# Output projection of a Mamba-2 style block: high-part matmuls of a chunk first, low-part matmuls last

### Which function is being tuned?

```python
yg = y.reshape(b, l, G, GROUP_SIZE)              # G = 8, GROUP_SIZE = 1024
var = jnp.mean(yg * yg, axis=-1, keepdims=True)
y = (yg * jax.lax.rsqrt(var + EPS)).reshape(b, l, DIN) * norm_w
return y @ out_proj_w.T                          # 8192 -> 512
...
x = _layernorm(x + mixer(x))
x = _layernorm(x + ffn(x))
```

### Which lines change?

In `out_chunk` and `out_last` the 8 matmuls with `y_lo` are taken out of the loop over tiles and put behind the 16 with `y_hi`. The waits for `y_lo` move with them, between the two loops. In `out_last` the two small matmuls of the squares stood after twelve matmuls (`k == TPG // 2`), and now stand after the sixth pair, again after twelve. Number, shapes and operands of the matmuls stay. `out_part`, which makes part of chunks 0 and 1 of the last group, is not touched.

```diff
@@ out_chunk
                 if c == 0:
                     e.wait_ge(yhi_early, done(g + 1))
-                    e.wait_ge(ylo_early, done(g + 1))
                 for k in range(TPG):
                     if k == (TPG - 1 if c == 0 else 0):
                         e.wait_ge(yhi_ok, done(q + 1))
-                        e.wait_ge(ylo_ok, done(q + 1))
                     e.matmul(po[:, r, :], y_hi[:, r, k, :], wo_hi[:, k, :], start=(k == 0), stop=False)
                     e.matmul(po[:, r, :], y_hi[:, r, k, :], wo_lo[:, k, :], start=False, stop=False)
+                if c == 0:
+                    e.wait_ge(ylo_early, done(g + 1))
+                e.wait_ge(ylo_ok, done(q + 1))
+                for k in range(TPG):
                     mm = e.matmul(po[:, r, :], y_lo[:, r, k, :], wo_hi[:, k, :], start=False, stop=(k == TPG - 1))
                 mm.then_inc(pe_out, 1)
@@ out_last
                 e.wait_ge(yhi_ok, done(q + 1))
-                e.wait_ge(ylo_ok, done(q + 1))
                 for k in range(TPG):
-                    if k == TPG // 2:
+                    e.matmul(po[:, r, :], hi[:, k, :], wo_hi[:, k, :], start=(k == 0), stop=False)
+                    e.matmul(po[:, r, :], hi[:, k, :], wo_lo[:, k, :], start=False, stop=False)
+                    if k == 5:
                         s = 0 if c == 2 else c - 1
                         if s >= 2:
                             e.wait_ge(ms_ok, done(q - c + s - 1))
                         squares(q - c + s, s % 2)
-                    e.matmul(po[:, r, :], hi[:, k, :], wo_hi[:, k, :], start=(k == 0), stop=False)
-                    e.matmul(po[:, r, :], hi[:, k, :], wo_lo[:, k, :], start=False, stop=False)
+                e.wait_ge(ylo_ok, done(q + 1))
+                for k in range(TPG):
                     mm = e.matmul(po[:, r, :], lo[:, k, :], wo_hi[:, k, :], start=False, stop=(k == TPG - 1))
                 mm.then_inc(pe_out, 1)
```

### Where does the old version spend its time?

How to read it: one execution, slowest core, us unless ns; L and a number is a source line. 1 busy time by engine, 2 the same in 40 slices (tenths; PEclk the granted TensorE clock), 3 DMA queues, 4 the chain that set the end, 5 groups by cost and what they waited for, 6 DMA issues and landing times.

```text
span 1772.0 us, 33150 instructions
## 1 busy us (share of the span) xinstructions
PE 1746.6 (99%) x10359; PEld 1472.4 (83%) x10359; DVE 1343.4 (76%) x1619; ACT 1137.1 (64%) x2138; POOL 719.8 (41%) x713
## 2 busy tenths in 40 slices
PE   7999999999999999999999999999999999999998
PEld 6888888888888888888888888888888888778877
DVE  7788868886888778886888688877888688874444
ACT  4788648873788468863887378746886388542221
POOL 1465226531555136522653155513552265443310
PEclk9999999999999999999999999999999999999999
DMA  5333113311232023311331023202331133112301
GB/s 172 102 115 106 38 53 107 121 63 36 83 124 101 6 77 118 102 40 53 107 117 66 30 88 124 101 6 73 122 101 41 47 113 105 60 35 77 83 17 41
DMA packets 58056, 140.43 MB, mean 79 GB/s; under 512 B 7120, under 2 KB 18672, under 8 KB 49840
## 3 DMA queue, kind: packets, MB, share of 16 engines
q1 hardware_dynamic: 58032, 140.13, 23.7%
HBM read 137.49 MB, written 2.62 MB: 79 GB/s over the span
## 4 chain that ended last, share of the span: by engine, by line
PE 88%; DVE 7%; issue 3%; ACT 1%; POOL 1%; DMA 0%; DVEq 0%; ACTq 0%; POOLq 0%
PE pz L449 8%; PE pz L451 8%; PE pz L450 8%; PE px L449 8%; PE px L451 7%; PE px L450 7%; PE pd L531 7%; PE pd L554 5%; PE pd L555 5%; PE pd L556 5%; PE pw L541 5%; PE pw L520 5%; PE pw L511 3%; PE pd L812 1%; PE pd L813 1%
## 5 line engine op out<-in xcount | busy, mean ns | idle before, releaser
L885 ACT ACTIVATE L<-Ab,a_col 128x128 f32<-128x128 f32 x1024 | 306.9, 388 | 10.1 <-POOL a_col L1635 5.8
L1170 DVE SCALAR_TENSOR_TENSOR u<-px,convx,u 128x1022 f32<-128x1022 f32 (+2 forms) x213 | 272.5, 1279 | 25.8 <-DVE u L1170 9.8
L449 PE MATMUL pz<-hT_hi,wz_hi 128*128 128x512 f32 (+1 forms) x664 | 271.1, 408 | 0.0
L449 PE MATMUL px<-hT_hi,wx_hi 128*128 128x512 f32 (+1 forms) x656 | 262.2, 400 | 0.9 <-POOL wx_lo L1659 0.5
L451 PE MATMUL pz<-hT_hi,wz_lo 128*128 128x512 f32 (+1 forms) x664 | 259.8, 391 | 0.0
L450 PE MATMUL pz<-hT_lo,wz_hi 128*128 128x512 f32 (+1 forms) x664 | 259.5, 391 | 0.0
L451 PE MATMUL px<-hT_hi,wx_lo 128*128 128x512 f32 (+1 forms) x656 | 255.9, 390 | 0.0
L450 PE MATMUL px<-hT_lo,wx_hi 128*128 128x512 f32 (+1 forms) x656 | 255.7, 390 | 0.0
L1206 DVE TENSOR_TENSOR L<-L,G 128x1024 f32<-128x1024 f32 x128 | 166.9, 1343 | 89.9 <-ACT L L897 89.9
L310 POOL TENSOR_TENSOR xsd<-xs,w_st 128x384 f32<-128x384 f32 x126 | 102.0, 831 | 252.8 <-DVE xs L1212 252.8
L554 PE MATMUL pd<-wo_hi,y_hi 128*128 128x512 f32 x448 | 178.8, 399 | 1.5 <-DVE y_lo L1285 1.5
(11 more groups left out here) (202 smaller groups left out, 3700.4 us busy)
## 6 DMA issues: line engine op xcount, KB each, us to landing
Ab<-acum_scr SPq DMA_DIRECT2D x64, 1024.0 KB, 4.7
wx_raw<-in_wpair SPq DMA_DIRECT2D x73, 256.0 KB, 3.0
wz_raw<-in_wpair SPq DMA_DIRECT2D x73, 256.0 KB, 3.1
wo_raw<-in_wo SPq DMA_DIRECT2D x64, 256.0 KB, 2.6
wx_raw<-in_w1T SPq DMA_DIRECT2D x10, 256.0 KB, 2.9
wz_raw<-in_w3T SPq DMA_DIRECT2D x10, 256.0 KB, 2.9
wo_raw<-in_w2T SPq DMA_DIRECT2D x10, 256.0 KB, 3.0
y<-in_hT SPq DMA_DIRECT2D x4, 512.0 KB, 6.5
```

The costliest lines, as they stand in the source:

```text
L449: e.matmul(ps[0:rows, b, :], w_hi[:, k, 0:rows], hT_hi[:, k, t], start=(k == 0), stop=False)
L885: a = e.activation(L[:, h, c, :], Ab[:, h, c * P:(c + 1) * P], ACT.Relu, bias=a_col[:, c, h:h + 1], scale=-1.0)
L1170: e.scalar_tensor_tensor(u3[:, :, back:LEN], ps[:, :, 0:LEN - back], w(TAPS - 1 - back), u3[:, :, back:LEN], ALU.mult, ALU.add).then_inc(s ...
```

### How fast was the old version?

| | |
|---|---|
| time, median of 3 runs | 1774.4 us (1774.08 to 1774.58) |
| the profiled execution's own time | 1773.76 us |
| its span in the trace | 1772.0 us |
| TensorE matmuls | 1746.6 us busy, 99% of the span, 10359 matmuls |
| VectorE | 1343.4 us, 76% |
| ScalarE | 1137.1 us, 64% |
| GpSimd | 719.8 us, 41% |
| `y_hi*wo_hi` in `out_chunk`, L554 | 448 matmuls, 178.8 us, mean 399 ns, idle before them 1.5 us |
| `y_hi*wo_lo` in `out_chunk`, L555 | 448 matmuls, 174.8 us, mean 390 ns, idle 0.0 us |
| `y_lo*wo_hi` in `out_chunk`, L556 | 448 matmuls, 174.4 us, mean 389 ns, idle 0.0 us |

### What was predicted before the run?

TensorE, busy for 99% of the span in the output chunks and last to end, was taken to set the time. Closing seven gaps of 0.36 us gives 1774.4 - 2.5 = 1771.9 us, range 1770.6 to 1774.2.

### Did it help?

New time over old: 0.9986, so close to no change.

| | before | after |
|---|---|---|
| time, median of 22 runs each | 1774.32 us (1773.71 to 1776.28) | 1771.64 us (1771.08 to 1772.73) |
| span of the profiled execution | 1772.0 us | 1769.8 us |
| TensorE busy | 1746.6 us | 1746.1 us |

The ratio is 0.9986, 95% interval 0.998 to 0.9992: the change saves 2.7 us in the medians, 0.14% by the ratio. That lies in the predicted range, close to the predicted 1771.9 us. The busy time of TensorE hardly moves, so the gain is idle time.

What follows compares the result with a forecast made beforehand.

Steps and rivals of the forecast that it cites:

- Size of the wait: Between the squares of chunk 0 and chunk 1: 0.49 us against 0.13 us elsewhere, so 0.36 us lost, seven times.
- Lateness of `y_lo` as the cause: At chunk 1 of each looped group: y_lo, computed from 194.35 to 195.57, holds the start until 195.72, costing 0.36 us.
- All of the gain at chunk 1: In the seven looped groups: the gap before chunk 1 closes, 7 x 0.36 = 2.5 us, all on the chain.
- The sum: Whole kernel: 1774.4 - 2.5 = 1771.9 us, 0.14% less.
- No new wait at the last tile of chunk 0: Chunk 0: last tile reached after 14 matmuls, not 21, at 193.0; its y_hi is ready at 190.74, so no wait.
- Nothing from the last group: In `out_last`: no chunk waits for y_lo, and the squares stand behind twelve matmuls as before.
- No gap by the wait in the middle of a chunk: Between y_hi and y_lo matmuls: the even 0.227 us in chunk 0 across a satisfied wait speaks against a new gap.
- The strongest way to a slower kernel: Mid-chunk wait breaks weight loads: 0.1 us in 62 chunks, 6.2 us less 2.5, 1778.1 us; slower by over 0.2%: 0.07.

### Why the time was predicted rightly, and the step that was too short

The main cause: TensorE, the engine that ends last, started chunk 1 of each of the seven looped groups 0.36 us late because it waited at the chunk's start for a `y_lo` that is only needed by eight of the 24 matmuls. The change lets the sixteen others go first. The groups became 0.35 us shorter (192.24 to 191.89 us), 7 x 0.35 = 2.5 us, and the time fell from 1774.32 to 1771.64 us.

- **Size of the wait.** The prediction took it from the starts of two rows, the squares and the next matmul: 0.49 us where `y_lo` is late, 0.13 us where it isn't, so 0.36 us, seven times. Right: after the change the step is 0.13 us. The list of waits would have given only 0.2 us each, 1.5 us in all, as it counts idle time from the modelled end of the row before.
- **Lateness of `y_lo` as the cause.** Right. With the matmuls in the new order and the waits left where they were, the kernel took 1774.23 us and kept the 0.49 us. With `y_lo` of chunk 1 made 1.43 us later in the old order, each group became 1.43 us longer (1783.75 us); in the new order the same delay cost nothing (1772.27 us).
- **All of the gain at chunk 1.** This step was too short. The prediction looked at the one late chunk and took it that the 0.36 us stay gained, without asking whether a later `y_lo` is ready when TensorE comes sooner. With chunk 1 alone changed a group was only 0.13 us shorter: TensorE came 0.36 us sooner to chunk 3, whose `y_lo` had had 0.09 us of room, and waited 0.21 us there. The sum held because the change moves the wait in chunk 3 as well, which the prediction hadn't counted on: that part of the agreement is luck. With chunks 1 and 3 alone changed the kernel took 1771.92 us and its groups 191.89 us, all of the gain; with all but chunk 1 changed it took 1773.88 us and its groups 192.23 us, none of it.
- **No new wait at the last tile of chunk 0.** Right. Its matmuls with `y_hi` now come after 14 others and not after 21, at 193.51, and its `y_hi` was ready at 191.31.
- **Nothing from the last group.** Right, but the row of waits that the prediction gives for it lists `out_chunk` alone. The full list of the kernel before has for `out_last` only a wait of 0.6 us for `acc`, none for `y_lo`; and with the last group left as before and chunks 1 and 3 changed, all of the gain is there.
- **No gap by the wait in the middle of a chunk.** Right. The last matmul with `y_hi` starts at 193.74 and the first with `y_lo` at 193.96, the usual 0.22 us, and a chunk takes 5.68 to 5.69 us from squares to squares in either order. The strongest way to a slower kernel, 0.1 us lost in each of 62 chunks by a break in the weight loads, 6.2 us in all, didn't arise; no row gave the 0.1 us. In the Trainium skill, the page "TensorE: Matmul & The Clock Gate", section "Step-by-step: what each phase is for", says that weight loads are pulled ahead of running matmuls, where their row groups don't conflict or the load goes to the background weight buffer, while the matmuls keep their order. The trace agrees: the first weight load with `y_lo` starts at 193.74, 0.22 us ahead of its matmul, while matmuls with `y_hi` still run.
- **Why `y_lo` ends before its chunk starts.** From the end of `y_lo` to the start of the matmul it releases there are 0.15 us in the kernel before (195.57 to 195.72) and 0.14 us in the same kernel with `y_lo` made later (197.61 to 197.75). In the Trainium skill, the page "Perfetto Trace Analysis", section "Per-engine timelines", says that the end shown for a VectorE instruction is the write's acknowledgement, and that the semaphore is seen by the other engines only after it; the 0.14 to 0.15 us agree with that.

What stays open: the medians differ by 2.7 us and seven groups give 2.5 us. The 0.2 us left are within the spread of the runs, and nothing in the trace was found for them.

### What carries over to other kernels?

When a product is summed from parts and one part is made later than the others, do first what is ready and wait for the late part only in front of the matmuls that read it; a few microseconds of other work then hide it. Before counting on one closed wait, look at the next buffers of the same stage and at how much room they have at the sooner start: here the second one had 0.09 us and would have taken back more than half. When an effect is smaller than the scatter of the times, measure it by a length inside the trace that repeats, such as one turn of the loop, and look at the granted clock beside it: here the time of the kernel with chunk 1 alone changed looked like 1.7 us gained, and its groups show 0.9 us. Measure such a wait by the starts of rows against the same place where nothing is late, not by the list of waits alone.

### What did the runs show of the hardware?

- A satisfied semaphore wait between two matmuls costs TensorE nothing that can be seen: 0.22 us from start to start across it in chunk 0 of group 0, and 5.68 to 5.69 us for each of the looped chunks of 24 matmuls, as without it.
- 0.14 to 0.15 us pass between the shown end of a VectorE instruction and the start of the matmul that waited for it (195.57 to 195.72, 197.61 to 197.75, 207.17 to 207.32).
- A wait can be missing from the list of waits: the 0.21 us lost before chunk 3, with chunk 1 alone changed, are in the starts of the rows (0.35 us in place of 0.14), but the row has no wait behind it: the row before, the two squares, is shown as busy for 0.28 us, which leaves 0.08 us of idle time.
- One execution can have a stretch of 3.4 us at 1.2 GHz that another hasn't. In five of the eight traces it lies in the last group, and from the last squares of group 6 to the first of the last group they take 149.67 to 149.82 us. The three without it there take 148.63 to 148.92 us.
